# A fused two-layer graph kernel: the last pass shared among DVE, ACT and Pool, its batch-norm sums partly made ahead, and its start-up constants moved to Pool

### Which function is being tuned?

```python
# x [8, 1024, 512], adj [8, 1024, 1024]
def L0(x, adj, mean, precision, W):                 # 4 Gaussian kernels
    w = exp(-0.5 * (adj[..., None] - mean) ** 2 / (1e-14 + precision ** 2))
    w = w / sum(w, axis=-1)
    ws = sum(w, axis=2)                             # [b, k, 4]
    return einsum('bknd,nod->bkno', ws[..., None] * x[:, :, None, :], W).reshape(b, k, -1)

def L1(x, adj, router_w, router_b, expert_w, gamma, beta):   # 4 experts
    top1 = argmax(x.mean(axis=1) @ router_w + router_b)
    out = adj @ (x @ expert_w[top1])
    # batch norm: mean and variance of out over all rows of all batches of one expert
    y = (out - mean[top1]) * rsqrt(var[top1] + 1e-5) * gamma[top1] + beta[top1]
    return relu(y)

x = layernorm(x + L0(x, adj, ...))
x = layernorm(x + L1(x, adj, ...))
```

### What was edited?

Constants: 1/sqrt(2(precision^2 + 1e-14)) is computed on Pool with one power, ahead of its first cut, in place of logarithm and exponential on ACT and a correction on DVE; ACT loads each spread register just before the square that uses it. Batch norm: the weighted sums over seven batches are formed while the last batch's product still runs; after it only one batch is added, and the scales of the first batch of the last pass are formed before those of the other seven. The last unit's statistics are read straight from PSUM. The first relu is cut into pieces of 128, 384 and 512 columns. Last pass: even rows keep their statistics on DVE; for odd rows the add also accumulates the row's sum, and ACT squares the centred row with an accumulated sum. Pool makes 1/std with a power and normalizes 56 of the 64 rows, ACT 4, DVE the last 4. Every batch has y buffers of its own, the fetches wait for other events, and only the stores of the first three batches stand among the fetches in the queue.

```diff
+        r_mv = adj_in[:, 2, 0:8 * T].rearrange("p (i t s) -> p i t s", i=4, s=2)
+        r_neg, r_std, r_nmr = (adj_in[:, 2, k * 4 * T:(k + 1) * 4 * T].rearrange("p (i t) -> p i t", i=4) for k in (2, 3, 4))
...
         o_areas = [parts(wgt_flat, 1),
                    [part(wgt_flat, 0), flat(adj_cut[:], "a h n").bitcast(F32)],
+                   [flat(x_turn[:], "s a h c n").bitcast(F32), flat(w0T[:], "a c n").bitcast(F32)],
                    parts(adjT_flat, 2),
                    parts(adjT_flat, 4),
-                   parts(x1p_flat, 2),
-                   [flat(x_turn[:], "s a h c n").bitcast(F32), flat(w_sel[:], "a c n").bitcast(F32)]]
+                   [part(x1p_flat, 3), flat(w_sel[:], "a c n").bitcast(F32)]]
         y_areas = [None,
                    parts(adjT_flat, 0),
                    parts(x1p_flat, 0),
+                   [part(flat(adj_in[:], "a n"), 0), part(x1p_flat, 2)],
...
+            [h.rearrange("p (t n) -> p t n", t=G) for h in y] for y in y_areas[1:] + o_areas[2:4]]
...
+        def even_rows(j):
+
+            return (j + 1) // 2 if j <= END_ROWS else END_ROWS // 2 + j - END_ROWS
+
+        def is_even(j):
+            return j % 2 == 0 or j >= END_ROWS
...
+                    if n == 2:
+                        sp.wait_ge(pe_h, TILES)
+                    elif n == 3:
+                        sp.wait_ge(pe_z, TILES - T)
+                    elif n == 4:
+                        sp.wait_ge(pe_z, TILES)
+                    elif n == 5:
+                        sp.wait_ge(pe_o, TILES)
...
+            for n in range(RING):
                 fetch_o(n)
-                if 0 <= n - RING < NB:
-                    store_y(n - RING)
-                if 0 < n < NB:
+                if n > 0:
                     fetch_x1(n)
+            fetch_o(6)
+            store_y(0)
+            fetch_o(7)
+            store_y(1)
+            fetch_x1(6)
+            store_y(2)
+            fetch_x1(7)
+            for n in range(3, NB):
+                store_y(n)
...
+            pool.wait_ge(gauss_landed, 32)
+            pool.wait_ge(pool_half, 1)
+            g.tensor_tensor(two_var[:], two_var[:], two_var[:], ALU.mult).then_inc(pool_alpha, 1)
+            pool.wait_ge(pool_alpha, 1)
+            g.tensor_scalar(two_var[:], two_var[:], 1e-14, 2.0, ALU.add, ALU.mult).then_inc(pool_alpha, 1)
+            pool.wait_ge(pool_alpha, 2)
+            g.tensor_tensor(root[:], two_var[:], minus_half[:, 0:NK], ALU.pow).then_inc(pool_alpha, 1)
+            g.tensor_scalar(neg_mu[:], neg_mu[:], -1.0, 1.0, ALU.mult, ALU.mult).then_inc(pool_alpha, 1)
+            pool.wait_ge(pool_alpha, 4)
+            g.tensor_scalar(spread_of[:], root[:], 1.0 / ADJ_SCALE, 1.0, ALU.mult, ALU.mult).then_inc(pool_gauss, 1)
+            g.tensor_tensor(neg_mu[:], neg_mu[:], root[:], ALU.mult).then_inc(pool_gauss, 1)
...
+            def inverse_std(n, first, last):
+
+                at, even, odd = n % 4, slice(first, last, 2), slice(first + 1, last, 2)
+                pool.wait_ge(dve_mv2, even_rows(n * T + last))
+                g.tensor_scalar(r_neg[:, at, even], r_mv[:, at, even, 0], -1.0, 1.0, ALU.mult, ALU.mult).then_inc(pool_small, 1)
+                g.tensor_scalar(r_std[:, at, even], r_mv[:, at, even, 1], 1.0, OUT_EPS, ALU.mult, ALU.add).then_inc(pool_small, 1)
+                pool.wait_ge(act_ssq, n * G + last // 2)
+                g.tensor_scalar(r_std[:, at, odd], r_mv[:, at, odd, 1], float(D) ** -3, OUT_EPS, ALU.mult, ALU.add).then_inc(pool_small, 1)
+                g.tensor_scalar(r_neg[:, at, odd], r_mv[:, at, odd, 0], -1.0 / D, 1.0, ALU.mult, ALU.mult).then_inc(pool_small, 1)
+                smalls[0] += 4
+                pool.wait_ge(pool_small, smalls[0])
+                g.tensor_tensor(r_std[:, at, first:last], r_std[:, at, first:last], minus_half[:, 0:last - first],
+                                ALU.pow).then_inc(pool_std, 1)
+                smalls[1] += 1
+                pool.wait_ge(pool_std, smalls[1])
+
+            def minus_mean_over_std(n, first, last):
+
+                at, rows = n % 4, slice(first, last)
+                g.tensor_tensor(r_nmr[:, at, rows], r_neg[:, at, rows], r_std[:, at, rows], ALU.mult).then_inc(pool_nmr, 1)
+
+            def norm_rows(n, rows):
+
+                for t in rows:
+                    row = y_row(n, t)
+                    g.tensor_scalar(row, row, r_neg[:, n % 4, t:t + 1], r_std[:, n % 4, t:t + 1],
+                                    ALU.add, ALU.mult).then_inc(pool_out, 1)
+
             for n in range(NB):
-
-                for h in range(2):
-                    r = n % 2 * 2 + h
-                    pool.wait_ge(act_rstd2, 2 * n + h + 1)
-                    wait(pool, act_out, (n - 2) * T + h * G + G)
-                    g.tensor_tensor(r_nmr[:, r, :], r_mv[:, r, :, 0], r_std[:, r, :], ALU.mult).then_inc(pool_nmr, 1)
-                    pool.wait_ge(pool_nmr, 4 * n + 2 * h + 1)
-                    g.tensor_scalar(r_nmr[:, r, :], r_nmr[:, r, :], -1.0, 1.0, ALU.mult, ALU.mult).then_inc(pool_nmr, 1)
+                if n in (0, NB - 1):
+                    inverse_std(n, 0, G)
+                    norm_rows(n, range(0, G))
+                if n == 0:
+                    inverse_std(n, G, T)
+                    norm_rows(n, range(G, T))
+                if 0 < n < NB - 1:
+                    inverse_std(n, 0, T)
+                    if n == NB - 2:
+                        minus_mean_over_std(n, G, T)
+                    norm_rows(n, range(0, G if n == NB - 2 else T))
...
-                    pieces = [slice(0, HALF), slice(HALF, NR)]
+                    pieces = [slice(0, P), slice(P, HALF), slice(HALF, NR)]
...
-                                     bias=b_bias[:, b, k:k + 1], scale=b_scale[:, b, k:k + 1]).then_inc(act_relu, 1)
-
-            def scales(n, h):
-
-                r = n % 2 * 2 + h
-                act.wait_ge(dve_mv2, n * T + (h + 1) * G)
-                s.activation(r_var[:, r, :], r_mv[:, r, :, 1], ACT.Ln, bias=eps_out).then_inc(act_lnv2, 1)
-                act.wait_ge(act_lnv2, 2 * n + h + 1)
-                s.activation(r_std[:, r, :], r_var[:, r, :], ACT.Exp, scale=-0.5).then_inc(act_rstd2, 1)
-
-            def norm(n, h, rows):
-                r = n % 2 * 2 + h
-                act.wait_ge(pool_nmr, 4 * n + 2 * h + 2)
+                                     bias=b_sb[:, b, C + k:C + k + 1], scale=b_sb[:, b, k:k + 1]).then_inc(act_relu, 1)
+
+            def odd_squares(n, h):
+
+                for t in (h * G + 1, h * G + 3):
+                    k = n * G + t // 2
+                    act.wait_ge(dve_y2, n * T + t + 1)
+                    wait(act, act_ssq, k - 1)
+                    s.activation(ps_z[:, k % 2, :], y_row(n, t), ACT.Square, bias=r_mv[:, n % 4, t, 0:1],
+                                 scale=-float(D), accum_out=r_mv[:, n % 4, t, 1:2]).then_inc(act_ssq, 1)
+
+            def norm(n, rows):
                 for t in rows:
-                    row = y_row(n % RING, h * G + t)
-                    s.activation(row, row, ACT.Identity, bias=r_nmr[:, r, t:t + 1],
-                                 scale=r_std[:, r, t:t + 1]).then_inc(act_out, 1)
-
-            for n in range(NB + 2):
+                    row = y_row(n, t)
+                    s.activation(row, row, ACT.Identity, bias=r_nmr[:, n % 4, t:t + 1],
+                                 scale=r_std[:, n % 4, t:t + 1]).then_inc(act_out, 1)
+
+            for n in range(NB + 1):
                 if n < NB:
                     relu(n, (0, 1))
                 if 0 <= n - 2:
-                    scales(n - 2, 1)
+                    odd_squares(n - 2, 1)
                 if n < NB:
                     relu(n, (2, 3))
-                if 0 <= n - 2:
-                    norm(n - 2, 1, range(0, 3))
-                if 0 <= n - 1 < NB:
-                    scales(n - 1, 0)
-                if 0 <= n - 2:
-                    norm(n - 2, 1, range(3, 4))
-                if 0 <= n - 1 < NB:
-                    norm(n - 1, 0, range(0, 4))
+                if 0 <= n - 1:
+                    odd_squares(n - 1, 0)
+            act.wait_ge(pool_nmr, 1)
+            norm(NB - 2, range(G, T))
+            act.wait_ge(dve_mv2, even_rows(NB * T))
+            s.activation(r_nmr[:, 3, G:T], r_mv[:, 3, G:T, 1], ACT.Ln, bias=eps_out).then_inc(act_last, 1)
+            act.wait_ge(act_last, 1)
+            s.activation(r_std[:, 3, G:T], r_nmr[:, 3, G:T], ACT.Exp, scale=-0.5).then_inc(act_last, 1)
...
+            def expert_partial():
+
+                older = NB - 1
+                dve.wait_ge(dve_omv, older)
+                dve.wait_ge(o_stored[1], KEPT // 2 * 16)
+                mean, square = o_mv[:, 0:older, :, 0], bn_a[:, 0:older * C].rearrange("p (b c) -> p b c", b=older)
+                then(v.tensor_tensor(square, mean, mean, ALU.mult))
+                then(v.tensor_tensor(o_mv[:, 0:older, :, 1], o_mv[:, 0:older, :, 1], square, ALU.add))
```

(151 more changed lines are left out.)

69 lines of the change are left out of this document (24 added, 45 removed).

### Where does the old version spend its time?

One profiled execution on the slowest core, in us unless ns is written; L12 is line 12 of the kernel. 1 busy time (PEld: TensorE's weight loads), 2 busy tenths in 40 slices (PEclk: granted clock), 3 DMA queues, 4 the chain that ended last, 5 costly groups with the idle time before them and its releaser, 6 DMA issues.

```text
span 926.6 us, 12505 instructions
## 1 busy us (share of the span) xinstructions
PE 766.6 (83%) x3922; PEld 362.6 (39%) x3922; DVE 783.0 (84%) x1702; ACT 799.0 (86%) x789; POOL 633.5 (68%) x712
## 2 busy tenths in 40 slices
PE   1445468899999999999999999999999899956652
PEld 1111123344444444444444344444444343425442
DVE  2999988999999999999999999999999712139995
ACT  4999989899999999999999999999999311139997
POOL 7499999999888888888888888888884400000000
PEclk8766679899999999999999999999999989987776
DMA  8599887888797779777877888898763003598896
GB/s 247 150 284 250 184 232 177 218 210 203 197 235 186 182 187 245 201 198 203 208 189 194 222 210 188 199 242 195 191 164 99 1 1 134 198 401 322 295 383 228
DMA packets 262676, 191.17 MB, mean 206 GB/s; under 512 B 210002, under 2 KB 210258, under 8 KB 261074
## 3 DMA queue, kind: packets, MB, share of 16 engines
q1 hardware_dynamic: 262322, 190.38, 74.8%
q10 hardware_dynamic: 288, 0.00, 0.0%
HBM read 91.52 MB, written 48.50 MB: 151 GB/s over the span
## 4 chain that ended last, share of the span: by engine, by line
DVE 49%; ACT 17%; POOL 16%; PE 10%; issue 5%; DMA 2%; SPq 0%; DVEq 0%; POOLq 0%; ACTq 0%
DVE wgt L749 19%; DVE ps_t L781 18%; DVE x_in L768 6%; PE ps_z L929 5%; ACT ps_t L530 4%; ACT ps_t L528 4%; POOL adj_cut L429 3%; PE ps_o L945 3%; POOL x_turn L440 2%; POOL adj_in L424 2%; POOL x1p L466 2%; POOL adj_cut L427 2%; ACT adjT L614 2%; PE ps_t L945 2%; DMA w_sel<-w_planes 1%
## 5 line engine op out<-in xcount | busy, mean ns | idle before, releaser
L929 PE MATMUL ps_z<-adjT,x1p 128*128 128x512 f16 x1536 | 346.5, 383 | 0.0
L914 PE MATMUL ps_h<-w0T,x_turn 128*128 128x512 f16 x768 | 196.3, 410 | 76.9 <-DVE x_in L768 54.1
L781 DVE TENSOR_TENSOR ps_t<-ps_t,wgt 128x1024 f32<-128x1024 f32 x192 | 235.9, 1229 | 15.0 <-ACT ps_t L524 10.6
L749 DVE SCALAR_TENSOR_TENSOR wgt<-wgt,ps_t 128x1024 f32<-128x1024 f32 x192 | 224.8, 1215 | 18.1 <-ACT ps_t L530 17.9
L929 PEld LDWEIGHTS ps_z<-adjT,x1p 128*128 128x128 f16 x1536 | 150.8, 99 | 183.0 <-issue 7.1
L513 ACT ACTIVATE wgt<-adj_in,neg_mu 128x1024 f32<-128x1024 f32 x192 | 205.6, 1134 | 5.5 <-issue 5.4
L519 ACT ACTIVATE wgt<-wgt 128x3072 f32<-128x3072 f32 x64 | 176.5, 2758 | 0.0
L945 PE MATMUL ps_o<-zT,w_sel 128*128 128x512 f16 x684 | 159.9, 384 | 6.2 <-DMA w_sel<-w_planes 6.1
L914 PEld LDWEIGHTS ps_h<-w0T,x_turn 128*128 128x128 f16 x768 | 76.1, 103 | 186.5 <-issue 94.0
L429 POOL TENSOR_TENSOR adj_cut<-adj_in,adj_cut 128x1024 f16<-128x1024 f32 x64 | 136.6, 2134 | 5.3
L492 POOL TENSOR_TENSOR r_nmr<-r_mv,r_std 128x4 f32<-128x4 f32 x16 | 3.2, 199 | 170.7 <-ACT r_std L607 170.7
(11 more groups left out here) (164 smaller groups left out, 864.0 us busy)
## 6 DMA issues: line engine op xcount, KB each, us to landing
adj_in<-in_adj_dram SPq DMA_DIRECT2D x64, 512.0 KB, 4.0
x_in<-in_x_dram SPq DMA_DIRECT2D x64, 256.0 KB, 4.4
x_spill<-x_in SPq DMA_DIRECT2D x28, 512.0 KB, 3.3
out_spill<-o_stage SPq DMA_DIRECT2D x49, 256.0 KB, 3.0
w_sel<-w_planes SPq DMA_DIRECT2D x8, 1024.0 KB, 6.0
adjT<-x_spill SPq DMA_DIRECT2D x6, 1024.0 KB, 9.6
out_dram<-adjT SPq DMA_DIRECT2D x6, 1024.0 KB, 12.0
adjT<-out_spill SPq DMA_DIRECT2D x4, 1024.0 KB, 9.9
```

The costliest lines, as they stand in the source:

```text
L749: v.scalar_tensor_tensor(out=wgt[:, m % 2, j, :], in0=wgt[:, m % 2, j, :], scalar=SUM_SCALE / W0_SCALE, in1=tot, op0=ALU.mult, op1=ALU.mul ...
L781: v.tensor_tensor(tot, tot, wgt[:, n % 2, j, :], ALU.add).then_inc(dve_tot, 1)
L914: last = te.matmul(ps_h[:, n % 2, :], xT[:, n % 2, left, c, :], w0T[:, right, c, :], start=(c + i == 0), stop=(c == C - 1 and i == 2))
L929: last = te.matmul(ps_z[:, u % 2, :], x1p[:, b % 2, left, t, k * P:(k + 1) * P], adjT[:, b % 2, right, t, half * HALF:(half + 1) * HALF], ...
```

### How long did it take before?

| | |
|---|---|
| median of three executions | 925.3 us (924.48 to 925.61) |
| the profiled execution: its time, its span | 928.54 us, 926.6 us |
| busy of the span: PE, DVE, ACT, Pool | 766.6, 783.0, 799.0, 633.5 us |
| start: Gaussian parameters landed / Pool's first cut / ACT's first square | 7.4 / 6.25 / 14.53 us |
| last statistics of the second layer's output | 822.53 us |
| first relu / first transpose of the last pass | 829.04 / 832.02 us |
| 854 to 865 us, in the last pass: PE, DVE, ACT, Pool busy of 11.0 us | 7.27, 11.00, 10.94, 0.79 us |
| granted TensorE clock there, DMA in GB/s | 0.69, 282 |
| last aggregate on DVE ends / last normalization on ACT ends / end of the span | 917.4 / 921.8 / 926.6 us |

### What was expected?

The prediction took small serial work at the start, before the last pass and in it as what the change shortens, with engine limits close together at 9 us a batch. 925.3 - 14 - 4.5 - 2 - 1 = 903.8 us; range 896 to 914.

### What happened to the run time?

New time over old: 0.9825, so faster.

The changed kernel takes 908.6 us (median of four executions, 907.58 to 911.44) where the kernel before takes 925.3 us: ratio 0.9825, interval 0.9802 to 0.9849. Timed again beside its variants on another chip it took 909.1 us against 925.0 us, ratio 0.9818 (0.9798 to 0.9838). So the change saves 16 to 17 us. The profiled execution has a span of 909.7 us.

A forecast was written before the change was run, and what follows sets the result against it.

The forecast's parts named there:

- Pitch of the last pass: Last pass: 9 us a batch, 2 us less in each of eight batches; 14 us after the filling.
- What sets that pitch: Last pass, per batch: limits close together, ACT about 8 us, DVE 7.8, Pool 8 to 9.5, transposes about 8.4.
- Filling: Last pass: filling the longer chain costs about 2 us of the gain.
- The end of the pass: Final rows of the last pass: they lose Pool's two steps and run on DVE, 2 us gained.
- Between the products and the pass: Last statistics to first transpose: early partial sums, two instructions for ten, first relu of 128 columns; 4.5 us off.
- The start: Kernel start: ACT gets its constants about 3 us earlier, Pool's first cut comes 3 us later; 1 us gained.

### Why the time was forecast right and three steps of the sum were not

The forecast was 904 us (896 to 914), faster; measured were 908.6 us. Its sum promised 21.5 us, and 16.7 came. The main cause of the gain is the last pass: from the first relu to the end it takes 87.4 us in place of 97.6, because ACT's 11.02 us a batch gave way to Pool's 8.90 us. With the constants and batch norm changed alone, and the last pass as before, the kernel took 918.6 us against 925.0 us, so about 9.5 of the 16 us are the last pass. That the sum came within 5 us of the time is in part luck: the end of the pass fell 4.8 us short of its term, the steps ahead of the pass 1.6 us and its pitch with the filling 1.0 us, and the start gave back 2.5 us that nobody had counted on.

- **Pitch of the last pass: right.** It was taken as 9 us a batch, worth 16 us over eight batches before the filling. Measured are 8.90 us; the five full batches and the last two save 10.5 and 5.0 us. The 5.0 us are not the pitch alone, as Pool normalizes only four rows of each of the last two batches, ACT and DVE the other four.
- **What sets that pitch: left open by the forecast.** It saw four engines close together: it had ACT at 8, DVE at 7.8, Pool at 8 to 9.5 and PE at 8.4 us. It is Pool alone: eight rows are 6.05 us, the power 1.65 us, four small instructions and the gaps the rest. ACT's two halves follow each other every 3.68 us, 7.4 us a batch, and DVE's pairs of rows every 1.88 us, 7.5 us. PE was busy for at most 7.03 of 9 us at a mixed clock (0.69). Its 8.4 us were too high from the start: before, about eight rows kept it busy for 7.27 of 11 us at the same clock. With a multiplication in the power's place Pool's pitch fell to 7.4 us and the pass by 6.0 us.
- **Filling: right.** 2 us were forecast, 2.5 us measured: the first normalized row of batch 1 waits for Pool's 1/std, and that for ACT's squares, which stand behind the relus of the batches after it. With a multiplication in the power's place that row came 1.4 us sooner after the first relu, which is the power's own time, so the rest of the filling is ACT's.
- **The end of the pass: wrong, 2 us gained forecast, 2.8 us lost.** The forecast had the final rows lose two steps of Pool and run on DVE, and took the last row for the end. DVE normalizes its four rows in 1.9 us, but Pool finishes later, and what ends the kernel are four stores of 1 MB that are all issued after batch 6 is ready: 13 us, of which 7.6 us come after the last row (4.8 us before). The DMA was idle for about 3 us just ahead of them. Changing the order of the last two stores alone moved nothing (86.84 us from the first relu to the end against 86.80 us). With the last four rows' 1/std made earlier and their store put first, the first of the four stores came about 4 us earlier, filled most of that gap and shortened the stretch by 2.1 to 2.7 us.
- **Between the products and the pass: mis-sized, 4.5 us forecast, 2.9 us measured.** The forecast counted early sums, fewer instructions and a first relu of 128 columns. The steps ahead of the first relu are shorter by 2.9 us. The other 1.3 us, a first transpose sooner after the first relu, did not reach the end. ACT sets the pace there, and cutting the first batch's relus into twelve pieces in place of eight cost it 1.1 us (9.13 us in place of 8.02 us, with the two relus behind them). With this part and the constants changed alone, the stretch from the first relu to the end was 97.8 us, 97.6 us before.
- **The start: mis-sized, 1 us forecast, 3.5 us measured.** With the constants alone changed the kernel took 922.2 us against 925.7 us. The forecast set Pool's later first cut (8.97 us in place of 6.25) against ACT's earlier first square. But the first tiles hang on ACT and DVE: in the changed kernel the first square came at 10.59 us in place of 14.53, DVE's first sums at 18.82 in place of 22.76, the second tile's at 32.00 in place of 35.74, and Pool had the slack to catch up.

The measured terms make the sum: 10.2 us from the first relu to the end, 2.9 us ahead of it and 3.5 us at the start are 16.6 us, of 16.8 us. On another chip the stretch from the first relu on took 86.8 us against 97.8 us with the last pass as before. With these 11.0 us the terms would make 17.4 us, where 16.0 us were measured there. So the terms, each read from single traces, fit to 1 or 2 us and no better.

What Pool costs for a row was read from its rows before (783 ns) and held (774 ns). The Trainium skill, GPSIMD Engine Reference, on elementwise cycle accounting, gives about 1.8 cycles an element for a tight loop and 769 ns measured for 512 elements; the trace agrees.

### What carries over to other kernels?

When work is moved from the limiting engine to an idle one, add up the idle one's instructions with their small helpers and gaps: it soon paces the stage, here at 8.9 us a batch with ACT and DVE near 7.5. Where a stage ends in large stores, count the last ones from the first that must wait for the new limit; bytes divided by the rate can outlast the last instruction, and an idle stretch of the DMA just before them is what could have been used. A gain at the very start of a pipeline is kept if the engine that gains is the one that the pipeline waits for, and starting the next engine sooner gives nothing where the first one sets the pace, the less so if the smaller pieces cost it time.

### What did the runs show of the hardware?

- The power on Pool grows with the columns: 0.70 us for two, 1.02 us for four, 1.65 us for eight, so about 0.16 us a column, where a multiplication of 128x8 took 0.20 us.
- While DVE normalized its four rows from one SBUF place to the same (896.59 to 898.51 us), two of Pool's small instructions took 0.49 and 0.38 us in place of 0.19, and the power of four columns 1.20 us in place of 1.02. Where DVE's four rows came earlier (889.65 to 891.57 us) the stretching moved with them: 0.33 and 0.38 us in place of 0.20 and 1.82 us in place of 1.65 for the power of eight columns, while the power of four was back at 1.02 us. The Trainium skill, SBUF — State Buffer, on the two separate sides, says that DVE in a two-port mode and Pool share one pair of ports, which one of them holds for a whole instruction while the other waits; the traces agree that Pool is held up, and do not show in which mode DVE ran. The lines of the changed kernel, and behind them those with DVE's rows made earlier:

```profile
896.59 1.92 DVE L966 TENSOR_SCALAR adjT<-adjT,adj_in 128x512 f32<-128x512 f32 x4 [7.41 <-ACT adj_in L703]
896.70 0.49 POOL L530 TENSOR_SCALAR adj_in<-adj_in 128x2 f32<-128x2 f32 x1
...
897.73 1.20 POOL L534 TENSOR_TENSOR adj_in<-adj_in,minus_half 128x4 f32<-128x4 f32 x1
```

```profile
891.24 1.82 POOL L537 TENSOR_TENSOR adj_in<-adj_in,minus_half 128x8 f32<-128x8 f32 x1
...
897.40 1.02 POOL L537 TENSOR_TENSOR adj_in<-adj_in,minus_half 128x4 f32<-128x4 f32 x1
```

- With stores and fetches in flight the DMA engines moved 384 to 407 GB/s over 36 us (with the power left out, 851 to 887 us), and about 380 GB/s in the last 4 MB of stores.
